# Two graph layers in split fp32: another rule for who makes the low parts, fewer unsplit column blocks, the copy ahead of the high part

## The edit

Whether VectorE or GpSimd makes a low part in the first pass is decided when the program is built, by a running account of both engines' times (hundredths of a microsecond) in place of odd and even. `NATIVES` falls from 45 column blocks to 30. For a unit whose low part is VectorE's, ScalarE writes the copy in PSUM first and the high part in SBUF after it; the copy now waits for the unit's load itself. The second pass is as before.

```diff
-LAG = 0
-NATIVES = [11, 9, 8, 6, 5, 4, 2, 0, 0, 0, 0, 0, 0, 0, 0, 0, 0, 0, 0, 0]
-SHARED = 20
-NATIVE_ORDER = list(range(18, 7, -1))
+NATIVES = [8, 6, 5, 4, 3, 2, 1, 1, 0, 0, 0, 0, 0, 0, 0, 0, 0, 0, 0, 0]
+SUM_TIME, LOW_TIME, SIDE_TIME = 116, 114, 18
+POOL_TIME, POOL_SIDE = 242, 20
+PATIENCE = 60
+NATIVE_ORDER = list(range(18, 10, -1))
...
+class Makers:
+    def __init__(self):
+        self.vector = self.pool = 0
+
+    def choose(self, split, u):
+        self.vector += SUM_TIME + SIDE_TIME
+        pool = split and u < UNITS - 1 and self.pool + POOL_TIME <= self.vector + LOW_TIME + PATIENCE
+        if pool:
+            self.pool += POOL_TIME
+        elif split:
+            self.vector += LOW_TIME
+        self.pool = max(self.pool + POOL_SIDE, self.vector - PATIENCE)
+        return pool
...
-                    pool = split and phase == 1 and b < SHARED and u % 2 == 1 and u < UNITS - 1
+                    pool = phase == 1 and makers.choose(split, u)
...
             def copy_up(t):
                 if t.m:
                     act.wait_ge(lows_made, t.m)
                 elif t.phase == 1:
                     act.wait_ge(h_sum, BLOCKS)
+                act.wait_ge(raw_in[t.slot], landed(t.loads))
                 act.activation(high_in_psum(t).bitcast(F32R), raw(t), ACT.Copy).then_inc(psum_highs, 1)
...
+                    if by_vector(t):
+                        copy_up(t)
                     if t.split:
                         round_up(t)
-                    if t.at >= LAG and by_vector(PLAN[t.at - LAG]):
-                        copy_up(PLAN[t.at - LAG])
-            for t in PLAN[SUMMED - LAG:SUMMED]:
-                if by_vector(t):
-                    copy_up(t)
```

More of the change, by code:

```diff
@@ L135, in all_units @@
     taken = [0, 0]
+    makers = Makers()
     for phase in (1, 2):
```

## The program it belongs to

```python
def layer0(user_feat, item_feat, adj, W_item, b_item, W_user, b_user):
    h = item_feat @ W_item.T + b_item
    b = user_feat @ W_user.T + b_user
    return relu(adj @ h + b)

def layer1(x, adj, W, b):
    adj = adj + eye(N)
    deg = adj.sum(axis=1)
    deg_inv_sqrt = where(isinf(deg ** -0.5), 0.0, deg ** -0.5)
    return (deg_inv_sqrt[:, None] * adj * deg_inv_sqrt[None, :]) @ (x @ W.T + b)

h = maximum(layernorm(x), 0.0)                 # x: 10000 x 128, adj: 10000 x 10000, fp32
x = x + layer0(h, item_feat, adj, W_item, b_item, W_user, b_user)
h = maximum(layernorm(x), 0.0)
x = x + layer1(h, adj, W_out, b_out)
```

## The kernel as it stood

| | |
|---|---|
| time, median of 3 | 2321.57 us |
| profiled execution, its time and its span | 2324.44 us, 2322.6 us |
| TensorE (PE) busy | 2285.9 us, 98% |
| VectorE (DVE) busy | 2045.3 us, 88% |
| ScalarE (ACT) busy | 1639.6 us, 71% |
| GpSimd (POOL) busy | 892.5 us, 38% |
| moved by DMA | 662.77 MB, mean 285 GB/s |
| granted TensorE clock, mean | 0.996 |

### Profiler output for the unedited kernel

The page is one execution under the profiler, slowest core; times in us unless marked ns, Lnnn a source line. Parts: engine busy times, 40 slices in busy tenths (PEclk is TensorE's granted clock), DMA queues, the critical chain, the costliest instruction groups (busy, mean ns, idle before and its releaser), DMA issues.

```text
span 2322.6 us, 32032 instructions
## 1 busy us (share of the span) xinstructions
PE 2285.9 (98%) x10134; PEld 1806.6 (78%) x10134; DVE 2045.3 (88%) x3088; ACT 1639.6 (71%) x1896; POOL 892.5 (38%) x527
## 2 busy tenths in 40 slices
PE   7999999999999999999999999999999999999998
PEld 5566666777788888888888888888896888888887
DVE  7899999999999999889788787777787899989997
ACT  3455666788888778777777666666676777777775
POOL 1234444555565555555454454545430000000001
PEclk8999999999999999999999999999999999999999
DMA  7888888888787777677676665666589999999998
GB/s 271 308 312 298 293 292 292 282 295 270 259 281 258 250 258 266 223 243 247 206 248 217 214 225 198 225 202 219 178 298 340 396 398 392 396 390 394 389 389 300
DMA packets 193439, 662.77 MB, mean 285 GB/s; under 512 B 22563, under 2 KB 23123, under 8 KB 193269
## 3 DMA queue, kind: packets, MB, share of 16 engines
q1 hardware_dynamic: 174944, 620.45, 76.1%
q10 hardware_dynamic: 13396, 24.27, 3.0%
q0 software_dynamic: 4928, 16.01, 1.8%
HBM read 641.74 MB, written 16.01 MB: 283 GB/s over the span
## 4 chain that ended last, share of the span: by engine, by line
PE 83%; DVE 7%; issue 5%; DMA 3%; ACT 1%; POOL 1%; ACTq 0%; DVEq 0%; POOLq 0%; SPq 0%
PE z L803 51%; PE z L810 25%; PE z L794 4%; DVE acc L681 3%; DMA adj<-in_adj_main 2%; DVE adj_low L663 2%; PE ps_r L852 1%; PE z L878 1%; PE ps_r L825 1%; PE ps_t L820 1%; POOL adj_low L355 1%; PE ps_r L833 1%; ACT ps_high L467 0%; DMA s_high<-x 0%; ACT adj_high L459 0%
## 5 line engine op out<-in xcount | busy, mean ns | idle before, releaser
L459 ACT ACTIVATE adj_high<-adj 128x1024 fp32r<-128x1024 f32 (+1 forms) x1142 | 1156.6, 1024 | 525.1 <-PE z L803 201.9
L355 POOL TENSOR_TENSOR adj_low<-adj,adj_high 128x1024 fp32r<-128x1024 f32 (+1 forms) x335 | 785.3, 2346 | 731.1 <-ACT adj_high L459 728.8
L681 DVE TENSOR_TENSOR acc<-acc,adj 128x512 f32<-128x512 f32 (+1 forms) x1480 | 899.1, 676 | 2.4 <-issue 0.2
L803 PE MATMUL z<-adj_high,h_high 128*128 128x512 f32 (+2 forms) x1700 | 689.8, 407 | 1.9 <-ACT r_t L490 1.9
L803 PE MATMUL z<-adj_high,h_low 128*128 128x512 f32 (+2 forms) x1700 | 651.8, 384 | 0.0
L663 DVE TENSOR_TENSOR adj_low<-adj,ps_high 128x1024 fp32r<-128x1024 f32 (+2 forms) x375 | 434.3, 1158 | 186.0 <-ACT ps_high L467 185.6
L663 DVE TENSOR_TENSOR adj_low<-adj,adj_high 128x1024 fp32r<-128x1024 f32 (+2 forms) x432 | 504.1, 1188 | 59.6 <-ACT adj_high L459 37.6
L810 PE MATMUL z<-adj_low,h_high 128*128 128x512 f32 (+2 forms) x1700 | 520.9, 386 | 5.4 <-POOL adj_low L355 2.5
L803 PE MATMUL z<-adj_high,s_high 128*128 128x512 f32 (+1 forms) x1280 | 494.7, 387 | 2.4 <-ACT adj_high L459 2.4
L803 PE MATMUL z<-adj_high,s_low 128*128 128x512 f32 (+1 forms) x1280 | 491.1, 385 | 0.0
L467 ACT ACTIVATE ps_high<-adj 128x1024 fp32r<-128x1024 f32 (+2 forms) x375 | 363.4, 969 | 99.7 <-DVE adj_low L663 98.9
(11 more groups left out here) (92 smaller groups left out, 833.0 us busy)
## 6 DMA issues: line engine op xcount, KB each, us to landing
adj<-in_adj_main SPq DMA_DIRECT2D x1146, 512.0 KB, 5.0
adj<-in_adj_rest SPq DMA_DIRECT2D x46, 272.0 KB, 3.0
x_in<-in_x ACTq DMA_DIRECT2D x40, 256.0 KB, 5.7
adj<-in_item_t SPq DMA_DIRECT2D x10, 512.0 KB, 5.8
x_dram<-x ACTq DMA_DIRECT2D x20, 256.0 KB, 4.0
out_dram<-normed POOLq DMA_DIRECT2D x19, 256.0 KB, 5.1
part_dram<-part ACTq DMA_DIRECT2D x18, 256.0 KB, 2.0
x<-x_dram POOLq DMA_DIRECT2D x10, 256.0 KB, 6.5
```

Of the source, the lines that this page charges most:

```text
L355: pool.tensor_tensor(low(t), raw(t), high(t).bitcast(F32), ALU.subtract).then_inc(pool_lows, 1)
L459: act.activation(high(t), raw(t), ACT.Copy).then_inc(highs_made, 1)
L681: dve.tensor_tensor(acc[:, at], acc[:, at], raw(t)[:, at], ALU.add).then_inc(row_sums, 1)
L803: last = pe.matmul(z[:, 0:w], chunk(features[k], first + i)[0:t.rows, :], high(t)[:, i * w:(i + 1) * w], start=starts and i == 0 and k == ...
```

## On the chip

New time over old: 1.002, so close to no change.

The kernel after takes 2328.11 us (median of 15 runs, 2324.76 to 2330.09) against 2323.34 us for the kernel before beside it (15 runs, 2319.69 to 2327.90): ratio 1.002, 95% interval 1.0012 to 1.0027. It is slower by about 5 us, 0.2%. Forecast were 2296 us, within 2280 to 2312.

The account below looks back on a forecast made before the run. The prediction took VectorE to bound the first pass before about 700 us and TensorE after. 12 us less TensorE work and some 14 us of its idle time filled made 26 us, giving 2296 us, between 2280 and 2312.

Parts of the forecast that it names:

- VectorE sets the pace before 700 us: First pass before about 700 us: VectorE, busy 76 of 80 us, limits the kernel; TensorE is full from 710 us.
- GpSimd gets about three quarters of the split units of row block 2, VectorE keeps about 8 low parts: Row block 2: the account gives GpSimd about three quarters of 30 split units, so VectorE needs 5 us less, near 66.
- TensorE has about 3.5 us to spare in row block 2, some 14 us in all to fill, and 12 us less to do: 26 us: Row blocks 0 to 7: TensorE's spare time is filled and its work falls, 26 us gained; row block 2 goes 72 to 67.5.
- 12 us less TensorE work: First pass, mostly row blocks 0 to 7: 15 column blocks newly split save TensorE 0.79 us each, 12 us in all.
- The order on ScalarE matters little: ScalarE's new order of copy and high part should matter little; no size given.
- The way to the other side: 710 to 1740 us: GpSimd's low parts and delayed high parts starve TensorE 2 to 3%, over 30 us; chance of slower 0.08.

## Review

### Why the prediction was wrong

**The main cause.** The change spares TensorE 12 us of work, and TensorE lost them again waiting for VectorE, which got no relief. From 70 to 970 us it waited 1.6 us for VectorE's low parts in the kernel before and 16.8 us in the kernel after (its idle time in all rose from 12.0 to 22.1 us), and behind such waits its clock fell. The new account was to move low parts from VectorE to GpSimd; it gave GpSimd 370 of 740, one half. In row blocks 0 to 7 VectorE made 7 low parts more than before (1.21 us each), because more column blocks are split there. The number that shows it: with the account's constant PATIENCE raised from 60 to 62 and nothing else, GpSimd makes 455 and VectorE 285, TensorE waits 4.0 us for VectorE's low parts, and the kernel takes 2315.5 us in place of 2328.1, which is 7 us faster than the kernel before. And with the cut in unsplit column blocks as the only change, the kernel before went from 2322.0 to 2325.2 us, and TensorE waited 9.6 us for VectorE's low parts.

**"VectorE sets the pace before 700 us": wrong for the kernel before.** The prediction read it from 283 matmuls in 80 us against 363 later. But the early stretch holds unsplit column blocks, whose plain fp32 matmuls are longer: TensorE was busy 77.65 of the 80 us. In row block 2 it was idle 1.3 us of 72.0 and VectorE 3.5. With 41 of the 45 unsplit column blocks kept and VectorE relieved of 105 of its 375 low parts (new account, PATIENCE 62, new order) the time was that of the kernel before, 2323.0 against 2322.0 us. VectorE became what TensorE waits for only with the change.

**"GpSimd gets about three quarters of the split units of row block 2, VectorE keeps about 8 low parts": wrong, and this step turned the sign.** VectorE had 15, before 13. I balanced the two engines' rates and did not follow the account step by step. By its rule, from the floor of -0.60 us one unit on GpSimd leads to a balance of +0.68 us where at most +0.66 is allowed, so the next goes to VectorE, and the floor then forgets the credit. The result is alternation throughout.

**"TensorE has about 3.5 us to spare in row block 2, some 14 us in all to fill, and 12 us less to do: 26 us": mis-sized.** Its idle time in that row block was 72.00 - 70.71 = 1.3 us, not 3.5; the estimate took a matmul at 0.22 us and 4 us of small work and left out what the busy row already told. In all it was 12.0 of 900 us from 70 to 970 us, near the 14, but none of it was filled: 22.1 us in the kernel after, and 12.2 us even with 62% of the low parts on GpSimd. What that run gained over the kernel before, 7 us, is less than the 12 us of work spared. Its 2315.5 us, too, lie outside the range given. In row block 2 TensorE was then busy 69.85 of 70.60 us, so a further shift of low parts had at most 0.75 us to gain there.

**"12 us less TensorE work": there, but not cashed.** With the alternating account the cut in unsplit column blocks, 45 to 30, was worth 0.4 us (2328.5 to 2328.1); with VectorE relieved (PATIENCE 62) the cut from 41 to 30 was worth 7.5 us (2323.0 to 2315.5). The two parts of the change only pay together, and one of them did not happen.

**What the prediction left out: what GpSimd's low parts run beside.** Two small operations of VectorE read both inputs in SBUF, and each that began while GpSimd made a low part ended only after it. Between 70 and 970 us they took VectorE 20.8 us in the kernel before and 38.7 in the kernel after. These 18 us are more than the 7 further low parts took it (8.5 us). This is read from the traces; no run moved GpSimd's low parts away from these operations and changed nothing else.

**"The order on ScalarE matters little": holds for the kernel after** (put back alone: 2327.9 us). It does not hold with odd and even units: there, with the new `NATIVES`, the kernel took 2325.2 us with the old order and 2328.1 with the new one (each beside runs of the kernel before at 2322.0 and 2322.4 us), and with the new one TensorE waited 9.3 us for ScalarE's high parts, with the old one not at all.

**The way to the other side, "2328 us": the number came true by luck.** It had GpSimd's low parts starve TensorE from 710 to 1740 us. Row blocks 12 to 17, from about 975 to 1560 us, took the same time in both kernels, and the run with 85 more low parts on GpSimd was faster. TensorE waited for VectorE's low parts instead, near row block ends (1.91 us in row block 2), and was slowed for some microseconds behind such a wait: granted clock 0.76 from 243 to 250 us. In the stretches of 80 us from 230 to 710 us the clock was 0.98, 1.00, 0.96, 0.99, 0.99 and 0.98, before 1.00 throughout. That is about (0.02 + 0.04 + 0.01 + 0.01 + 0.02) x 80 = 8 us of TensorE's clock in the profiled execution; since TensorE also waits there, it bounds the cost from above. Over the timed runs the mean granted clock was 0.9931 for the kernel after (15 runs) and 0.9954 for the kernel before (47 runs), 0.0023 of 2325 us or 5 us, again at most. Among the 15 runs, 0.001 less of clock went with about 1.15 us more of time, so an estimate from these numbers is that the clock has 2 to 3 us of the 5.

The Trainium skill, "TensorE: Matmul & The Clock Gate", in the section on HAM oscillation, tells of kernels whose clock falls again behind waits inside the loop, each fall paid anew; the trace agrees in kind, with the 0.76 above.

**What stays open.** The cut in unsplit column blocks alone explains 3 of the 5 us. The remaining 2 to 3 us appear with either of the other two parts and don't add up: account and order with the old `NATIVES` cost 6 us (2328.5), order with the new `NATIVES` 6 (2328.1), account with the new `NATIVES` 5.5 (2327.9), all three 5 to 6. With the old `NATIVES` the count of VectorE's low parts can't be the reason, for it makes one fewer in each row block than the kernel before; TensorE waits 12.6 us for them all the same. That trace has the two operations with both inputs in SBUF at 46.7 us in place of 20.8, which is the likeliest reason but was not tested by itself. For row blocks 8 and 9 (5.1 us) the alternation from even units is shown as the cause, since they return to 79.6 and 83.0 us with odd and even, and with them go TensorE's waits of 1.4 us for VectorE behind each start; why VectorE is late there was not tried. The account alone and the order alone, in the kernel before, were not tried either.

### What to carry to other kernels

A static balance of two engines is to be run by hand, or its outcome counted, before any time is worked out from it: here a floor that forgets credit and a threshold missed by 0.02 us made it a plain alternation. Ask of every saving which engine ends last in that stretch: 12 us less on TensorE were worth nothing while it waited for VectorE, and 11 of the 15 column blocks that made them up were worth 7.5 us once that was relieved. Take the room for a gain from the idle time of the next engine in the busy row (1.3 us of 72), not from a sum of unit costs, which missed 2 us of 72 and so more than doubled the room; nor from a count of matmuls where they are of two kinds. And where work moves to another engine, look what it will now run beside: GpSimd's low parts cost VectorE 18 us in operations that no one had touched.

### What the runs showed of the hardware

More work on GpSimd did not slow VectorE's low parts, which read one input in SBUF and one in PSUM. From 70 to 710 us, with PATIENCE 62 (first VectorE's low parts, then GpSimd's):

```profile
L681 DVE TENSOR_TENSOR adj_low<-adj,ps_high 128x1024 fp32r<-128x1024 f32 x99 | 119.9, 1211 | 16.9 <-ACT ps_high L488 10.5 <-PE z L828 6.2
```

```profile
L375 POOL TENSOR_TENSOR adj_low<-adj,adj_high 128x1024 fp32r<-128x1024 f32 x188 | 450.6, 2413 | 118.9 <-ACT adj_high L479 116.1 <-PE z L828 2.3
```

GpSimd is busy 451 us in place of 293, and a low part still takes VectorE 1211 ns and GpSimd 2413 ns (before 1211 and 2400). VectorE's operations with both inputs in SBUF were another matter. Between 70 and 970 us of the kernel after all 11 of `s_low` began while GpSimd made a low part; they took 0.74 to 1.92 us, and each ended 0.55 us after GpSimd's low part did. In the kernel before 10 of 11 had no low part of GpSimd beside them and took 0.67 to 0.68 us; the one that had took 1.63. The four `x` operations of a row block are short (0.34 us each), but in five row blocks of the kernel after one of them was held, and ended 0.15 us after GpSimd's low part.

The Trainium skill, "SBUF — State Buffer", in the section on its two separate sides, says that an operation of VectorE with two SBUF inputs and one of GpSimd that reads SBUF shut each other out. The trace agrees, with the 1.77 us in place of 0.68 above; and VectorE's low parts, which have only one input in SBUF, kept their 1211 ns.

A wait of 1.91 us of TensorE was followed by a stretch at the lower clock (granted 0.76 over 7 us), in a kernel where TensorE is busy 63.53 of the 66.80 us ahead of it. Of the seven executions with PATIENCE 62 the three at a mean granted clock of 0.996 to 0.997 took 2309.0 to 2312.7 us, the four at 0.992 to 0.994 took 2315.5 to 2317.2.
